# A graph-attention kernel: 12 of the 64 edge groups of each layer are summed through a weighted adjacency instead of gathered rows

## The edit

The first 12 groups of a layer ("dense") no longer gather. The other 52 run as before, in 13 turns of four slots; with each turn one dense group goes through three stages in three successive turns: scoring, building, closing. The node table (49 blocks of 128 nodes x 129) stays in SBUF, and is loaded again from `hidden` for the second layer. Of a dense group, each of the 13 tiles (128 edges, destinations in a span of at most 12) gives a matrix of 128 rows x 49 blocks x 12 destinations, product of two one-hot matrices, one of them weighed by alpha. ScalarE copies it to `cells`. Then 49 products of a table block with 156 columns of cells give the sum over the sources. The masks become bfloat16, `product` has 2 buffers instead of 4, and `window` 2 instead of 4.

```diff
+SPAN = 12
+COLS = K * SPAN
...
+    turns = (groups + RING + 1) // (RING + 1)
+    return turns, groups - RING * turns
...
+        BUILDS = {0: {"rows": (0, 1), "summed": (2, 3), "end": (4,)},
+                  1: {"features": (5, 6), "rows": (7, 8), "summed": (9, 10), "end": (11, 12)}}
+        SUMMED = {2: {"features": (0, 8), "rows": (8, 12), "summed": (12, 20), "end": (20, 26)},
+                  3: {"features": (26, 32), "rows": (32, 36), "summed": (36, 44), "end": (44, BLOCKS)}}
...
+                def low_hots(m):
+                    dve.wait_ge(src_row_loaded, 16 * m)
+                    V.tensor_scalar(src_row[:], src_row[:], partition[:, 0:1], None,
+                                    ALU.is_equal).then_inc(low_hots_made, 1)
...
+                def cell_factors(d, m, tiles):
+                    for c in tiles:
+                        done = K * (m - 1) + c
+                        wait_past(dve, built_high, done if c == 0 else done - 1)
+                        V.tensor_scalar(aimed[c % 2][:], column[:], of_group(row_c, d, c), alpha_c[:, c:c + 1],
+                                        ALU.is_equal, ALU.mult)
+                        V.tensor_scalar(keyed[c % 2][:], iota[:], of_group(key_c, d, c), None,
+                                        ALU.is_equal).then_inc(aimed_made, 1)
...
+                def pick_scores(l, m, part):
+                    for t in range(first, end):
+                        at = (t - first) * BLOCKS
+                        ins = T.matmul(ps_high[:, at:at + BLOCKS], src_row[:, t * P:(t + 1) * P],
+                                       table[:, :, C_RIDER], start=True, stop=True)
...
+                def build_cells(m, tiles):
+                    for c in tiles:
+                        done = K * (m - 1) + c
+                        pe.wait_ge(aimed_made, done + 1)
+                        wait_past(pe, low_taken, done)
+                        T.matmul(ps_low[:, 0:LOW_KEYS], aimed[c % 2][:], keyed[c % 2][:, 0:LOW_KEYS],
+                                 start=True, stop=True).then_inc(built_low, 1)
+                        wait_past(pe, high_taken, done)
+                        T.matmul(ps_high[:, 0:KEYS - LOW_KEYS], aimed[c % 2][:], keyed[c % 2][:, LOW_KEYS:KEYS],
+                                 start=True, stop=True).then_inc(built_high, 1)
+                def add_dense_edges(m):
+                    T.matmul(ps_sum_d[:, 0:S_COLS], carry_d[:], sums_d[:], start=True, stop=False)
+                    for t in range(K):
+                        ins = T.matmul(ps_sum_d[:, 0:W], hot_edges[:, 0, t, 0:D], hot_edges[:, 1, t, :],
+                                       start=False, stop=False)
+                def sum_cells(l, m, blocks):
+                    for blk in range(first, end):
+                        ins = T.matmul(ps_low[:, 0:COLS], table[:, blk, 0:D], cells_of(blk),
+                                       start=blk == 0, stop=blk == BLOCKS - 1)
...
+                            def fill(place):
+                                if building(kind):
+                                    build_cells(of_built, BUILDS.get(slot, {}).get(place, ()))
+                                    if slot in SUMMED:
+                                        sum_cells(l, of_built, SUMMED[slot][place])
...
                             add_edges(slot, n, range(FEATURES_AT, rows_at))
+                            fill("rows")
                             if has_after:
                                 lay_rows(l, after_turn, after, n + 1, False)
...
                             ins.then_inc(summed_up, 1)
+                            fill("summed")
                             if has_after:
                                 back_to_columns(after, n + 1)
```

More of the change, by code:

```diff
@@ L1 @@
+import math
 from contextlib import ExitStack
@@ L40, with split @@
 S_COLS = 2 * W
-JUNK = 4
+JUNK = 2
+SPAN = 12
+COLS = K * SPAN
+HALF = COLS // 2
+def split(groups):
+    turns = (groups + RING + 1) // (RING + 1)
+    return turns, groups - RING * turns
 E_OF = (2, 3, 0, 1)
@@ new lines, in gnn_program @@
+        src_row = sb("src_row", [P, GROUP])
+        iota = sb("iota", [P, KEYS])
+        keyed = [sb(f"keyed{b}", [P, KEYS]) for b in range(2)]
+        aimed = [sb(f"aimed{b}", [P, P]) for b in range(2)]
+        row_c = sb("row_c", [P, GD, K])
+        key_c = sb("key_c", [P, GD, K])
+        block_p = sb("block_p", [P, GD, K])
+        place_at = sb("place_at", [HALF, 2, GD])
+        alpha_rows = sb("alpha_rows", [K, P])
+        alpha_c = sb("alpha_c", [P, K])
+        picked = sb("picked", [P, 2, BLOCKS])
@@ L511, in body @@
[L511 to L518, removed]
+                                load_edges(GD + i, slot)
+                                if slot == 0:
+                                    load_dense_rows(l, d, m)
@@ L520, in grouped @@
+                            if slot == 2 and closing(kind) and l == L - 1:
+                                load_residual(turn - 2)
+                            if slot == 3 and kind in ("middle", "last"):
+                                store_dense(l, turn - 3, m - 2)
+                        if kind == "first":
+                            if l == 0:
+                                store_features()
+                            else:
+                                load_table_again()
                     turns(sp, body)
-                for slot in range(RING):
-                    store(L - 1, G - RING + slot, slot, L * G - RING + slot + 1)
@@ new lines, in _ @@
+            step(V.tensor_tensor(step_c[:], dst_c[:], spare[1][:, 0:GD * K].rearrange("p (g k) -> p g k", k=K),
+                                 ALU.subtract))
+            step(V.tensor_scalar(wide_c[:], step_c[:], float(SPAN - 1), None, ALU.is_gt))
+            step(V.tensor_reduce(faults[:, 4:5], wide_c[:], AX.XY, ALU.max))
+            step(V.scalar_tensor_tensor(key_c[:], key_c[:], float(SPAN), step_c[:], ALU.mult, ALU.add))
+            for h in range(2):
+                step(V.tensor_scalar(place_at[:, h, :], places_f[:, h, :], spare[1][0:HALF, 2 * P + h:2 * P + h + 1],
+                                     None, ALU.add))
@@ new lines, in dense_parts @@
+                def dense_parts(l, d, m, n):
+                    dve.wait_ge(held_peak_made, l + 1)
+                    V.tensor_copy(joined_peak[:], held_peak[0:1, bass.ds(d, 1)]).then_inc(joined_peak_made, 1)
+                    dve.wait_ge(edges_d_loaded, 16 * m)
+                    dve.wait_ge(dst_d_scored, m)
+                    dve.wait_ge(hots_d_made, m)
+                    dve.wait_ge(part_made, K * n)
+                    for t in range(K):
+                        if t >= JUNK:
+                            dve.wait_ge(part_d_made, K * (m - 1) + t + 1 - JUNK)
+                        V.tensor_tensor_reduce(product[:, t % JUNK, :, :], hot_edges[:, :, t, 0:D], ps_dst_edge,
+                                               1.0, 0.0, ALU.mult, ALU.add,
+                                               part_d[:, t:t + 1]).then_inc(part_d_made, 1)
@@ new lines, in places, with dense_inverse @@
+                def places(d, m):
+                    wait_past(dve, summed_up_d, m - 1)
+                    for h in range(2):
+                        ins = V.tensor_scalar(place[:, h, :], column[0:HALF, :],
+                                              place_at[:, h, bass.ds(d, 1)], None, ALU.is_equal)
+                    ins.then_inc(place_made, 1)
+                def dense_inverse(m):
+                    dve.wait_ge(summed_up_d, m)
+                    V.tensor_scalar(total_d[:], ps_sum_d[:, C_ONE:C_ONE + 1], TINY, None,
+                                    ALU.max).then_inc(total_d_made, 1)
+                    dve.wait_ge(total_d_made, m)
+                    V.reciprocal(inv_total_d[:], total_d[:]).then_inc(inv_total_d_made, 1)
@@ L807, in grouped, with body @@
                         node_riders()
-                    score_group(l, 0, 0, False, nothing, nothing, l == 0)
-                    def body(turn, first, last):
+                    score_group(l, 0, 0, nothing, nothing, nothing, nothing, l == 0)
+                    V.tensor_copy(held_peak[0:1, GD - 1:GD], peak[0:1, 0, 0:1]).then_inc(held_peak_made, 1)
+                    def body(turn, kind):
+                        first, last = kind == "first", kind == "last"
+                        ours, built, closed = turn, turn - 1, turn - 2
+                        of_ours, of_built, of_closed = (l * GD + turn + 1 - k for k in range(3))
@@ new lines, in before_row @@
+                            def before_row():
+                                if late:
+                                    residual_sum(l, before[1], before[0])
+                                cell_factors(built, of_built, builds.get("summed", ()))
+                                if slot == 2 and scoring(kind):
+                                    picks(ours, of_ours, 0)
```

(76 more changed lines are left out.)

887 lines of the change are left out of this document (765 added, 122 removed).

## What the kernel has to compute

```python
for l in range(2):
    hh = h @ W[l]                      # nodes x 128
    rh = r_h @ Wr[l]                   # edges x 128
    hs = hh[src]
    e = hs @ a[:d] + (hh @ a[d:2*d])[dst] + rh @ a[2*d:]
    e = where(e > 0, e, 0.01 * e)
    alpha = segment_softmax(e, dst)
    agg = segment_sum(alpha[:, None] * (hs + rh), dst)
    h = relu(agg + hh @ Loop[l])
out = layernorm(x + h)
```

## The kernel as it stood

| | before |
|---|---|
| span of the profiled execution | 2155.7 us |
| TensorE busy (instructions) | 1683.2 us, 78% (7315) |
| VectorE busy | 1355.0 us, 63% (7317) |
| ScalarE busy | 759.7 us, 35% (2625) |
| GpSimd busy | 1585.5 us, 74% (1684) |
| granted TensorE clock, mean | 0.844 of full |
| chain of waits that ended last | GpSimd 43%, issue 22%, VectorE 16%, TensorE 15% |
| both DMA queues, share of 16 engines | 24.5% and 21.2% |
| TensorE idle before the row layout, on VectorE's `run_bwd` | 255.6 us in 128 groups |
| VectorE idle before `peak_b`, on TensorE | 474.9 us in 128 groups |
| VectorE idle before `score_raw`, on gathers | 68.6 us in 128 groups |

### Profiler output for the unedited kernel

How to read it: one execution, slowest core, us unless ns; L and a number is a source line. 1 busy time by engine, 2 the same in 40 slices (tenths; PEclk the granted TensorE clock), 3 DMA queues, 4 the chain that set the end, 5 groups by cost and what they waited for, 6 DMA issues and landing times.

```text
span 2155.7 us, 36563 instructions
## 1 busy us (share of the span) xinstructions
PE 1683.2 (78%) x7315; PEld 1181.9 (55%) x7315; DVE 1355.0 (63%) x7317; ACT 759.7 (35%) x2625; POOL 1585.5 (74%) x1684
## 2 busy tenths in 40 slices
PE   1688887878878778887847887888877778887787
PEld 1466555555655555555535555565555555655565
DVE  7666656655655665565535766676666667666665
ACT  0233433333433333333313433343433343343344
POOL 7567777777777777777557777777777777777774
PEclk7788988888888887888868878888888898788889
DMA  9444444544444444454424444454444444444442
GB/s 221 110 107 124 122 112 109 125 108 108 126 108 108 110 124 108 108 126 108 105 76 110 130 113 113 112 132 112 115 122 119 112 119 125 112 119 124 114 116 57
DMA packets 347018, 249.56 MB, mean 116 GB/s; under 512 B 52704, under 2 KB 319968, under 8 KB 346912
## 3 DMA queue, kind: packets, MB, share of 16 engines
q1 hardware_dynamic: 293664, 138.61, 24.5%
q0 software_dynamic: 53248, 109.98, 21.2%
HBM read 236.66 MB, written 11.79 MB: 115 GB/s over the span
## 4 chain that ended last, share of the span: by engine, by line
POOL 43%; issue 22%; DVE 16%; PE 15%; DMA 3%; DVEq 1%; SPq 1%; POOLq 0%; ACT 0%
POOL planes L369 43%; PE ps_sum L1046 9%; DVE product L706 5%; DVE planes L671 4%; DMA planes<-hidden,src_idx 2%; PE ps_chain L1029 1%; PE ps_sum L1055 1%; DVE score_part L706 1%; PE ps_chain L1021 1%; PE ps_chain L1023 1%; PE ps_chain L1022 1%; DMA src_idx<-src 1%; DVE peak L751 1%; DVE peak_b L748 1%; DVE product L716 0%
## 5 line engine op out<-in xcount | busy, mean ns | idle before, releaser
L1046 PE MATMUL ps_sum<-planes 128*128 128x260 f32 x3328 | 1091.1, 478 | 1.0 <-ACT planes L1182 0.3
L369 POOL DMA_INDIRECT planes<-hidden,src_idx x832 | 789.9, 949 | 278.8 <-issue 250.8
L369 POOL DMA_INDIRECT planes<-features,src_idx x780 | 741.0, 950 | 253.4 <-issue 241.0
L1046 PEld LDWEIGHTS ps_sum<-planes 128*128 128x128 f32 x3328 | 735.0, 237 | 199.8 <-ACT planes L1182 34.9
L706 DVE CUSTOM_DVE_ANT_0 product<-planes,ps_vec 128x256 f32<-128x256 f32 x1664 | 586.9, 416 | 21.3 <-DVE planes L671 13.4
L1182 ACT ACTIVATE planes<-planes,alpha 128x128 f32<-128x128 f32 x1664 | 525.3, 391 | 4.1
L671 DVE TENSOR_SCALAR planes<-column,rel 128x128 f32<-128x128 f32 x1664 | 345.6, 299 | 2.4 <-issue 0.2
L1149 ACT ACTIVATE window_t<-ps_turns 128x128 f32<-128x128 f32 x128 | 35.5, 277 | 883.6 <-PE ps_turns L986 854.5
L748 DVE SCALAR_TENSOR_TENSOR peak_b<-head_pen,ps_chain,peak_a 128x13 f32<-128x13 f32 (+1 forms) x128 | 30.5, 238 | 474.9 <-PE ps_chain L1029 474.9
L1021 PE MATMUL ps_chain<-shift_down,run_fwd 128*1 128x128 f32 x256 | 53.1, 292 | 255.6 <-DVE run_bwd L730 255.6
L1021 PEld LDWEIGHTS ps_chain<-shift_down,run_fwd 128*1 128x1 f32 x256 | 10.9, 81 | 293.5 <-DVE run_bwd L730 293.5
(11 more groups left out here) (158 smaller groups left out, 1544.9 us busy)
## 6 DMA issues: line engine op xcount, KB each, us to landing
planes<-edge_attr SPq DMA_DIRECT2D x128, 832.0 KB
planes<-hidden,src_idx POOLq DMA_INDIRECT x832
planes<-features,src_idx POOLq DMA_INDIRECT x780
hidden<-result SPq DMA_DIRECT2D x64, 64.5 KB
window<-x SPq DMA_DIRECT2D x64, 64.0 KB
window<-hidden SPq DMA_DIRECT2D x64, 64.0 KB
residual<-x SPq DMA_DIRECT2D x64, 64.0 KB
out<-result SPq DMA_DIRECT2D x64, 64.0 KB
```

Source lines behind the costliest of these rows:

```text
L369: nc.gpsimd.indirect_dma_start(planes[:, X_OF[slot], t, 0:width], None, what[0:N, :], bass.IndirectOffsetOnAxis(ap=src_idx[:, slot, t:t + ...
L1046: ins = T.matmul(ps_sum[b][:, 0:S_COLS], planes[:, HOT_OF[slot], t, 0:D], added_of(slot, t), start=t == 0, stop=alone and t == K - 1)
```

## Expected

GpSimd was taken to bound the kernel before, narrowly; after the change TensorE's 82 us plus 6 us of waits make an 88 us turn. 26 x 88 - 2 x 38 + 75 + 15 = 2302 us, taken as 2280, range 2080 to 2420.

## Measured

New time over old: 1.2537, so slower.

The changed kernel took 2712.16 us (median of 4 runs, 2709.5 to 2712.4) against 2162.74 us before (4 runs, 2161.75 to 2164.11). The ratio is 1.2537, with a 95% interval of 1.2515 to 1.2559. The forecast was 2280 us, in a range of 2080 to 2420.

The account below looks back on a forecast made before the run.

Parts of the forecast that it names:

- GpSimd sets the pace before, at 16.25 us a group, with little room: Kernel before: a gather starts every 1.25 us, 13 per group; 128 groups make 2080 of the 2156 us.
- A gathered group needs 10.7 us of TensorE: TensorE's time for one gathered group without waits, about 10.7 us, counted four times in a turn.
- A dense group needs 39 us of TensorE: TensorE per dense group: 14.0 us building, 14.0 summing, 3 edges, 3 picks, about 5 chain, transposes and weights.
- The column rate of 1.83 ns: TensorE's time per product column, from three products of 260 columns in 1.42 us in its undisturbed stretch; prices building and summing.
- VectorE gets 25 us a turn: Dense work added to VectorE, about 25 us a turn by its 0.21 us one-hots, beside some 42 us.
- Waits add 6 us a turn, so a turn takes 88 us: Loop turn: 82 us of TensorE's work plus 6 us for waits, since VectorE shares a loop with TensorE.
- the sum of 2302 us: Whole kernel: 26 x 88 - 2 x 38 + 75 + 15 for the longer start; taken as 2280 us.
- The fillers remove TensorE's idle gaps and with them the slow products: Filling work on TensorE removes idle gaps, after which five products take 3.89 us against 1.58 for three; already counted in the estimate.
- The pieces ahead of the column layout lengthen VectorE's wait: Dense pieces put ahead of the column layout lengthen VectorE's wait of 4.18 us before peak_b.
- The strongest way to a faster kernel, a turn of 77 us with every wait hidden,: TensorE stays at full clock and fillers hide every wait: turn 77 us, kernel 2020 us; chance of faster 0.22.

## Review

### Why the prediction was wrong

The main cause of the 549 us: a group that is summed without gathers costs 38.9 us of the kernel's time, and the gathers that it saves were worth 16.0 us. Both numbers come from the kernel with all work on these groups left out, which took 1777.74 us: (2712.16 - 1777.74) / 24 and (2162.05 - 1777.74) / 24. The work went from GpSimd, which ran beside the others, to TensorE (45 us a group by the trace) and VectorE (24 us a group), which wait for each other several times in every group. So a turn of the loop (four gathered groups and one dense group's worth of work) takes 102.0 us, 88.1 of them TensorE's work and 13.9 its waits, where four gathered groups alone take 65.0 us. Before, TensorE had idled 3.1 us a group and VectorE 6.0 us (the same sums of row starts over 60 groups), and only 0.5 us of that was VectorE's wait for gathers (68.6 us in 128); a gathered group, which a dense one replaces, had cost TensorE 13.2 us.

Point by point:

- *GpSimd sets the pace before, at 16.25 us a group, with little room.* Right. With the 24 groups left out, the kernel became 16.0 us shorter for each.
- *A gathered group needs 10.7 us of TensorE.* Right: 10.8 us (43.1 for four).
- *A dense group needs 39 us of TensorE.* Too small: 45.1 us. Building the cells took 17.8 us instead of 14.0, since a pair of products of 300 and 288 columns starts its successor only after 1.2 to 1.3 us at the full clock (from 808.12 to 809.39 in the trace of the changed kernel) instead of 1.08, and after 2.1 us at the slow one; summing took 15.8 instead of 14.0 us. The column rate of 1.83 ns was read from a stretch at full clock (granted clock 1.00), and the forecast priced all of the dense work at it, counting on idle gaps and slow products being gone.
- *VectorE gets 25 us a turn.* Right in size: 65.2 us of work in a turn, 41 of them for four gathered groups (10.25 us each before), which leaves 24.
- *Waits add 6 us a turn, so a turn takes 88 us.* This is the step that failed most: TensorE idled for 13.9 us, and the turn took 102.0 us in the first layer and 103.9 in the second. Six from the work and eight from the waits make the 14 us: the term for waits was less than half of what it measured, and TensorE's work was 6 us too small. Over the 22 full intervals from turn to turn (102.8 us on average) that is 326 us of the 408 between the sum of 2302 us and the span of 2710.6 us; the other 82 lie outside these intervals, at the ends and at the change of layer.
- *The fillers remove TensorE's idle gaps and with them the slow products.* In part. Gathered products did become faster: for four groups they took 25.6 us of TensorE, where they took 31.4 us in the kernel with no dense work. But TensorE idled 13.9 us a turn, hardly less than before (3.1 us in each of five groups). The gap before the row layout was filled in the first layer (6.1 us in ten turns) and not in the second (57.5 us in ten turns), and a new one of 4.4 us opened where VectorE makes its picks and one-hots ahead of the next result, and others of 2 us. The granted clock rose only from 0.85 to 0.90 over whole turns, so 20 us of a turn still ran at 1.2 GHz. The Trainium skill says under "TensorE: Matmul & The Clock Gate", Part 1: "the default state is throttled, and activity releases the throttle." The traces agree: after an idle time of 4.36 us, 12 instructions of 156 columns took 3.18 us at a granted clock of 0.50, where 16 took 2.28 us at 1.00 ahead of it.
- *The pieces ahead of the column layout lengthen VectorE's wait.* Right as a mechanism (3.7 to 5.0 us a group), and of small worth: with the column layout issued first the wait fell to 2.9 us in the first layer, and the kernel gained 32 us of the 549.
- *The strongest way to a faster kernel, a turn of 77 us with every wait hidden,* did not come near.

What the runs put in place of "TensorE's work plus 6 us": a turn is a loop through both engines. Leaving out 15.1 us a turn of TensorE's products (47 of the 49 of each sum over the blocks) gave 6.6 us for each dense group. Leaving out about 14 us a turn of VectorE's work (most one-hots, edge scores and factors of the dense groups) gave 6.4 us. Both together gave 14.9 us, as much as either engine's share: in the first layer far more than the two alone (188 us against 117), in the second somewhat less (171 against 190). Leaving out the building of 11 of the 13 tiles on TensorE, VectorE and ScalarE gave 10.9 us. Each engine's dense work is on the path for part of the turn, and a cut on one comes back in part as waiting for the other and as slow clock. The direction was forecast right; the forecast time was 16% below the measured one.

Two things stay open. The first of the four gathered groups of a turn takes 26.4 us when only two tiles are built, where it takes 18.4 us without any dense work. The difference lies between those two tiles, the alpha values' way through HBM, the closing stage, and the up to 4.1 us that VectorE spends without an instruction where the loop begins again; no run parts them. And with the building's products made narrow (12 columns for 300 and 288) the kernel became slower by 29 us. Most of that lies in the second layer (18 us), where the granted clock fell from 0.89 to 0.81 and the gathered products took 32.0 us a turn instead of 26.8; why the clock fell further there than in the first layer is not shown.

### What to carry to other kernels

When the limiting engine is only just ahead of the next one, moving work off it pays only as far as the engines that take it have free time: here TensorE's idle time in five groups, 3.1 us each or about 15 us, and the 13 us of the gathered group that goes, stood against 45 us of new work. Price a new piece as a step in the loop of engines that wait on each other, at the clock at which that stretch will run, and look for every place where one engine's added work is issued ahead of a result that the other waits for. A cut on one engine alone can then show less than half of the work taken out (6.6 of 15.1 us, 6.4 of 14 us); cut both in one run (14.9 us) before calling either the cause, and compare the phases of the kernel one by one, since here the two layers did not answer alike.

### What the runs showed of the hardware that was not expected

- Making 24 products a turn about 24 times narrower took nothing from the time: in the first layer the granted clock went from 0.90 to 0.84 and the gathered products from 25.6 to 29.7 us a turn, and the kernel from 2712 to 2741 us. With less work of its own in between, TensorE's remaining products ran slower.
- The least wait on TensorE did not go with the highest clock. With the column layout issued ahead of the dense piece the clock was 0.94 in the first layer (0.90 before that edit), while TensorE still idled 13.0 us a turn (13.9). With VectorE's dense work cut it idled only 10.8 us, at a clock of 0.90. Windows of the two kernels:

```profile
295.14:1190.05 894.91, 770.14 (x4151) 598.68 (x4150) 568.07 (x2952) 358.34 (x1171) 456.84 (x468) 0.94 0.36 94
...
285.97:1075.52 789.55, 697.82 (x3689) 550.69 (x3688) 392.04 (x2248) 320.79 (x1041) 401.03 (x416) 0.90 0.36 94
```

- The small round trip of the alpha values through HBM cost TensorE 32.3 us of waiting in ten turns of the second layer, and 6.1 us in ten turns of the first. Waits of the changed kernel in the second layer:

```profile
PE spare L1710 <- DMA alpha_rows<-alpha_table: 32.3, 10, 5.7
DVE alpha_c L1275 <- PE spare L1710: 28.3, 10, 3.5
```
